# A sum written with a pointer scalar, and one weight tile turned in an exchange of extrema

## What was changed

It does four things. The sum of the two extrema in `parameters` is written as `tensor_scalar` with the second operand as a pointer to a column, in place of `tensor_tensor`. The small operation behind the third exchange (column 7 of `aqp[:, 2]`) and the one behind the fourth (column 7 of `aqp[:, 3]`, now with a pointer scalar too) are issued behind the first large operations that follow, and are not waited for one by one. In the third exchange TensorE turns one more down weight between the transpose and the spreading product. ScalarE copies that weight and rounds another ahead of its wait for the parameters; the later calls in the sigmoid loop are counted on by one, so that the loop holds one copy and one rounding less.

```diff
@@ ScalarE
             weight_high(2 * FT + AHEAD + 2)
             round_weights(2 * FT + AHEAD + 4)
             a.activation(warm[:, :], nh[:, 0:1], ACT.Sigmoid)
+            weight_high(2 * FT + AHEAD + 3)
+            round_weights(2 * FT + AHEAD + 5)
             a.wait_ge(par_ready, 3)
...
-                if 0 < i < FT - 2 - AHEAD:
-                    weight_high(2 * FT + AHEAD + i + 2)
-                if 0 < i < FT - 4 - AHEAD:
-                    round_weights(2 * FT + AHEAD + i + 4)
+                if 0 < i < FT - 3 - AHEAD:
+                    weight_high(2 * FT + AHEAD + i + 3)
+                if 0 < i < FT - 5 - AHEAD:
+                    round_weights(2 * FT + AHEAD + i + 5)
@@ TensorE
-            def spread(k):
+            def spread(k, between=None):
                 pe.wait_ge(ext_ready, k + 1)
                 pe.transpose(bank(7)[0:2, 0:P], ext[:, :], ident[:, :]).then_inc(ext_t, 1)
+                if between:
+                    between()
                 pe.wait_ge(row_ready, k + 1)
...
-            spread(2)
+            spread(2, lambda: weight_transposes(2 * FT + AHEAD + 3))
...
-                if 2 * FT + AHEAD + 3 + u < NCH:
-                    weight_transposes(2 * FT + AHEAD + 3 + u)
+                if 2 * FT + AHEAD + 4 + u < NCH:
+                    weight_transposes(2 * FT + AHEAD + 4 + u)
@@ VectorE
-                own.link(tt(s, ext[:, 0:1], ext[:, 1:2], ALU.add))
+                own.link(ts(s, ext[:, 0:1], ext[:, 1:2], ALU.add))
...
             parameters(2, FT, 1.0, lambda: up_int(FT - 1))
-            own.link(ts(aqp[:, 2, 7:8], aqp[:, 2, 3:4], 2.0 ** -16, ALU.mult))
...
             for i in range(3):
                 gate_front(i)
+            own.mark(ts(aqp[:, 2, 7:8], aqp[:, 2, 3:4], 2.0 ** -16, ALU.mult))
...
             parameters(3, FT, aqp[:, 2, 7:8], lambda: k_mean(4))
-            own.link(tt(aqp[:, 3, 7:8], aqp[:, 3, 3:4], aqp[:, 1, 3:4], ALU.mult))
...
             product_int(0)
+            own.mark(ts(aqp[:, 3, 7:8], aqp[:, 3, 3:4], aqp[:, 1, 3:4], ALU.mult))
```

## The program it belongs to

```python
def act_qdq(x, bits=16):
    qmax = 2 ** bits - 1
    mn = jnp.minimum(jnp.min(x), 0.0)
    mx = jnp.maximum(jnp.max(x), 0.0)
    scale = jnp.maximum((mx - mn) / qmax, 1e-12)
    zp = jnp.clip(jnp.round(-mn / scale), 0, qmax)
    q = jnp.clip(jnp.round(x / scale) + zp, 0, qmax)
    return (q - zp) * scale
...
xq = act_qdq(x)
up = act_qdq(jnp.einsum('bsh,ih->bsi', xq, wu))
gate = act_qdq(jnp.einsum('bsh,ih->bsi', xq, wg))
sig = fixed_qdq(jax.nn.sigmoid(gate), sigmoid_scale)
gate = act_qdq(gate * sig)
o = act_qdq(gate * up)
return jnp.einsum('bsi,hi->bsh', o, wd)
```

## Where the time went without the edit

| | before |
|---|---|
| median of 3 runs | 846.35 us (846.0 to 847.76) |
| profiled execution, time / span | 843.38 us / 841.6 us |
| TensorE (PE) busy | 773.6 us (92%) |
| VectorE (DVE) busy | 616.1 us (73%) |
| ScalarE (ACT) busy | 534.5 us (64%) |
| GpSimd (POOL) busy | 460.8 us (55%) |

### One profiled run, no edit

How to read it: one execution, slowest core, us unless ns; L and a number is a source line. 1 busy time by engine, 2 the same in 40 slices (tenths; PEclk the granted TensorE clock), 3 DMA queues, 4 the chain that set the end, 5 groups by cost and what they waited for, 6 DMA issues and landing times.

```text
span 841.6 us, 13984 instructions
## 1 busy us (share of the span) xinstructions
PE 773.6 (92%) x4155; PEld 402.9 (48%) x4155; DVE 616.1 (73%) x1343; ACT 534.5 (64%) x996; POOL 460.8 (55%) x482
## 2 busy tenths in 40 slices
PE   0899989849879799999999999999999999999997
PEld 0345544424434355555555555555555565444443
DVE  6998878898975767667667766766766857765665
ACT  4869867788872566666666656666566647455551
POOL 1989957645635465565565565565565244334441
PEclk9999999979989999999999999999999999999999
DMA  8322332000020501311101111101100012233221
GB/s 327 113 88 76 88 101 76 1 0 1 1 100 1 174 8 43 126 52 50 50 6 44 50 50 50 50 0 50 50 0 0 1 39 76 76 113 110 77 75 50
DMA packets 13352, 51.38 MB, mean 61 GB/s; under 512 B 2033, under 2 KB 2289, under 8 KB 10498
## 3 DMA queue, kind: packets, MB, share of 16 engines
q1 hardware_dynamic: 13314, 50.90, 17.8%
HBM read 49.85 MB, written 1.05 MB: 60 GB/s over the span
## 4 chain that ended last, share of the span: by engine, by line
PE 72%; DVE 11%; POOL 6%; ACT 5%; issue 5%; DMA 1%; SPq 0%; DVEq 0%; POOLq 0%; ACTq 0%
PE ps L1014 21%; PE ps L1015 20%; PE ps L1016 20%; PE ps L1252 6%; ACT arena L651 3%; DVE arena L1398 3%; DVE arena L1395 3%; PE ps L1222 2%; POOL arena L461 1%; DVE arena L1392 1%; POOL arena L453 1%; POOL rk L483 1%; POOL arena L487 1%; PE ps L1069 1%; DMA nw<-in_norm_w 1%
## 5 line engine op out<-in xcount | busy, mean ns | idle before, releaser
L1014 PE MATMUL ps<-arena 128*128 128x512 f16 (+2 forms) x1020 | 381.6, 376 | 17.7 <-DVE arena L1398 7.8
L1015 PE MATMUL ps<-arena 128*128 128x512 f16 (+2 forms) x1020 | 380.9, 375 | 0.0
L1016 PE MATMUL ps<-arena 128*128 128x512 f16 (+2 forms) x1020 | 380.6, 375 | 0.0
L651 ACT ACTIVATE arena<-arena 128x512 f16<-128x512 f32 (+11 forms) x270 | 193.8, 735 | 67.5 <-POOL arena L575 28.2
L651 ACT ACTIVATE arena<-ps 128x512 f16<-128x512 f32 (+3 forms) x258 | 146.7, 627 | 105.0 <-PE ps L1016 75.1
L1014 PEld LDWEIGHTS ps<-arena 128*128 128x128 f16 (+1 forms) x1020 | 100.2, 98 | 130.4 <-issue 19.0
L601 POOL TENSOR_SCALAR arena<-arena,rden 128x512 f32<-128x512 f32 x128 | 88.9, 694 | 134.3 <-DVE rden L1742 125.5
L1016 PEld LDWEIGHTS ps<-arena 128*128 128x128 f16 (+1 forms) x1020 | 100.3, 98 | 116.8 <-issue 3.5
L1015 PEld LDWEIGHTS ps<-arena 128*128 128x128 f16 (+1 forms) x1020 | 100.2, 98 | 102.3 <-issue 2.7
L1727 DVE CUSTOM_DVE_ANT_0 arena<-ps,arena 128x512 f32<-128x512 f32 x128 | 85.0, 686 | 59.1 <-PE ps L1016 58.8
L1392 DVE TENSOR_TENSOR arena<-ps,arena 128x512 f16<-128x512 f32 x161 | 104.5, 683 | 18.7 <-ACT arena L651 18.2
(11 more groups left out here) (139 smaller groups left out, 761.3 us busy)
## 6 DMA issues: line engine op xcount, KB each, us to landing
arena<-in_moe_w SPq DMA_DIRECT2D x18, 768.0 KB, 4.3
arena<-in_ffn_w SPq DMA_DIRECT2D x33, 256.0 KB, 2.7
arena<-in_wq SPq DMA_DIRECT2D x8, 1024.0 KB, 4.8
arena<-in_wo SPq DMA_DIRECT2D x8, 1024.0 KB, 4.9
arena<-in_kv_w SPq DMA_DIRECT2D x4, 1024.0 KB, 5.7
arena<-in_ctx SPq DMA_DIRECT2D x1, 2048.0 KB, 9.2
arena<-in_ctx_t SPq DMA_DIRECT2D x2, 1024.0 KB, 14.4
arena<-in_x SPq DMA_DIRECT2D x1, 1024.0 KB, 4.9
```

Source lines behind the costliest of these rows:

```text
L651: return a.activation(out_, in_, ACT.Copy, scale=scale, bias=bias)
L1014: pe.matmul(out_, lhs[0], rhs[0], start=first, stop=False)
L1015: pe.matmul(out_, lhs[0], rhs[1], start=False, stop=False)
L1016: return pe.matmul(out_, lhs[1], rhs[0], start=False, stop=last)
```

## A guess before measuring

The prediction took ScalarE to be nearly full in the sigmoid loop's first part and VectorE in its second. Terms of 0.9, 1.2, 0.9 and 0.3 made 3.3 us, taken as 3.1, giving 843.2 us, range 841.3 to 845.9.

## Timing with the edit

About level: a run takes 0.46% less time than it did.

The kernel after takes 842.88 us (median of 5 runs, 841.04 to 844.79) where the kernel before takes 846.35 us (5 runs, 845.69 to 848.44). The ratio is 0.9954 with a 95% interval of 0.9932 to 0.9976, so it is faster by 0.24 to 0.68%, some 3.5 us by the medians. The forecast was 843.2 us.

The account below looks back on a forecast made before the run.

Parts of the forecast that it names:

- the third exchange: Exchange before the first gate tile: 0.73 us from the shorter sum plus 0.2 from moving a small operation, entered as 0.9.
- the loop: Sigmoid loop: ScalarE loses 1.86 us of work, part comes back through transposes and GpSimd, entered as 1.2 us.
- the first exchange: First exchange: the same saving from the sum as in the third, counted half, entered as 0.3 us.
- the fourth: Fourth exchange: as much from the sum as in the third, plus 0.2 us from a moved small operation, entered as 0.9.
- VectorE's spare time in the first part: First part of the sigmoid loop: VectorE has 3.3 us to spare; what this part gives back shifts everything behind it.
- ScalarE's 1.86 us of work: A copy of 0.58 and a rounding of 1.28 us fit into ScalarE's 3.34 us wait before its first sigmoid.
- the two things that the prediction expected to come back: In the loop: the earlier copy waits for its transposes, about 0.6 us, and GpSimd works beside VectorE's first gate tiles.
- The opposite case: Third exchange and loop: slow transposes delay spreading, GpSimd stretches gate tiles, about 848.5 us; slower by over 0.2% had 0.07.
- The sum of the extrema in the third exchange: Third exchange: the sum falls from 0.95 to about 0.22 us, 0.73 less on the path to the first gate tile.
- The two moved small operations: Third and fourth exchange: issuing them behind larger operations takes another 0.2 us, an estimate, off each.

## Looking back

### Why the prediction was right, and where its steps were not

**The main cause.** The kernel got 3.5 us faster (846.35 to 842.88 us) mainly because one more weight is turned and copied, and another one rounded, before the sigmoid loop starts. VectorE works in order, and in the first part of that loop it stood idle for 3.34 us, 3.20 of them waiting for ScalarE's copies of the weights whose low halves it had to form (1.78, 0.95 and 0.47 us). With the copy made ahead the idle time is 0.14 us, and the loop takes 29.44 us in place of 31.57. That is 2.1 us and not 3.2, as VectorE was busy 1.08 us longer in the same part (11.13 us in place of 10.05), for the most part where its operations ran beside GpSimd's. The rest of the loop, 18.2 us in which VectorE is busy without a break, kept its length in every kernel, so it simply starts earlier. With this weight move alone (turn, copy and rounding) the loop took 28.95 us and the kernel 843.41 us against 846.18, a ratio of 0.9966 with an interval of 0.9949 to 0.9983.

**The total was right.** Forecast were 843.2 us and a chance of 0.71 for faster; measured are 842.88. By a trace of the kernel before that went through the stretch ahead of the change at the same clock, the stages give 3.1 us: third exchange (from the reduction of the extrema to the first gate tile) 3.30 to 3.17 us, loop 31.57 to 29.44, fourth exchange 4.57 to 3.75, and the stretch from there to the first tile of the down sum 61.91 to 61.92. But the terms behind that total were off, in both directions: the third exchange was put at 0.9 us and gave 0.13, the loop at 1.2 and gave 2.1, the first exchange at 0.3 and gave nothing, the fourth at 0.9 and gave 0.82. That these came to 3.3 against 3.1 measured is in part luck.

**The loop: right in place, too small, and for a reason that holds only in part.** The prediction said that VectorE's spare time in the first part is what can be given back and that all behind it shifts. That is what the runs show. It took the gain as ScalarE's 1.86 us of work less what waiting for the transposes takes back, 1.2 us; measured are 2.1. This step failed in its reason. With the rounding alone moved ahead, 1.28 us less for ScalarE in the loop, the loop fell by 0.2 us only (31.36), and the kernel took 846.48 us against 845.66. With the transposes alone moved it did not fall at all (31.55). With transposes and the copy of 0.58 us it fell by 1.6 us (29.96), and with the rounding as well by 2.6 us (28.95). What counts first is not how much work ScalarE is rid of, but which result VectorE is waiting for. Once that wait was gone, what counted was how often VectorE met GpSimd: with transposes and copy a small VectorE operation started inside one of GpSimd's and took 0.98 us in place of 0.17, and the early rounding took that meeting away. Of the two things that the prediction expected to come back, one did: three gate tiles took 2.19 us beside GpSimd in place of 1.46. ScalarE did wait for transposes, 0.34 and 0.76 us, but VectorE's idle time of 0.14 us shows that this cost it next to nothing. The opposite case, that the four transposes would run slowly and the loop end later, did not come: they took 0.62 us at full clock (1.00 over the 1.2 us behind the reduction).

**The sum of the extrema in the third exchange: mis-sized.** This step failed. Forecast was 0.73 us, from one trace in which the operation took 0.95. In a second trace of the same kernel it took 0.16. With the sum changed alone the exchange took 3.35 us against 3.30, and the kernel 845.47 us, a ratio of 0.9990 with an interval of 0.9976 to 1.0004. The 0.95 us was a wait for a GpSimd operation that had begun 0.12 us before. The minimum of 159 ns in the row of before was the sign of it: an operation of a fixed shape that takes either 159 or 926 ns and more is waiting for something, and how often it does is not read from one execution. The change in this exchange was 0.13 us, not 0.9. Beside the weight move the sum may earn more: with that move but without the new sum the row met GpSimd twice (0.86 and 0.63 us) and the exchange took 4.62 us; with both it took 3.57, of which the loop took 0.49 back. The kernels' times do not show it (843.41 and 843.51 us). The first of these meetings goes back to TensorE's clock, which had fallen when it spread the extrema (0.58 us in place of 0.38), so that the sum started 0.20 us later; with the transposes alone moved the clock stayed full, and the sum took 0.16 us.

**The first exchange: missed.** Counted was 0.3 us, where half of 0.73 is 0.37; measured is nothing (4.68 and 4.67 us). The sum got 0.72 us shorter, and the last operation of the same row, which also reads two columns as tensors, went from 0.21 to 0.92 us: it now met GpSimd's next operation.

**The fourth exchange (from the next reduction to the first product tile): right in size, 0.82 us for a forecast of 0.9, with other parts and by luck.** Of it the sum brought 0.18 us (0.39 to 0.21), the small operation that no longer stands ahead of the first tile 0.19, and 0.46 came from TensorE, which reached its transposition 1.04 us after the reduction in place of 1.50. That last part was in no term of the forecast, and it cannot be put down to the change: in the other trace of the kernel before, TensorE took 0.95 us to get there, and in the other kernels between 0.27 and 1.73. With the rounding alone or the transposes alone moved, and the sum as it was, the exchange took 3.50 and 3.51 us.

**The two moved small operations: borne out** at 0.2 us each as far as the traces show it (0.19 in the fourth exchange; in the third, 1.34 us from the sum to the first tile against 1.53 with the weight move and the sum alone). They were not run by themselves.

**What stays open.** The times of one kernel spread over 3.8 to 7.5 us in 12 runs, so parts under 1 us are read from single traces, one of each kernel. The two measures do not agree in detail: from the reduction of the third exchange to the down sum the weight move alone gave 1.4 us by its trace (101.35 to 99.91) and 2.8 by the medians of the kernel, and with the sum added 3.4 (97.97) and 2.2. What a shorter fourth exchange is worth stays open too: with the transposes alone moved it was 1.06 us shorter, and 0.99 us was given back in the stretch up to the first tile of the down sum, where TensorE's first twelve products took 5.27 us in place of 4.68 at the lower clock.

### What to carry to other kernels

Where several engines hand tiles on in order, look in the stage for the engine that has idle time first and none later, and ask for which single result it stands still: moving that result ahead gave 1.6 us for 0.58 us of work, moving more than twice as much work by itself gave 0.2, and 1.0 when it came on top. Do not count the whole idle time as the gain: 3.2 us of it gave 2.1, as the engine then met another one on its way. Read an operation whose times fall into two groups as a wait, and take a second trace before its long time is entered as a gain. And when a wait for another engine is removed from one operation of a row, look at the next one that reads its operands in the same way, as it may take the wait over whole.

### What the runs showed of the hardware

**VectorE and GpSimd.** A VectorE operation that reads two tensors from SBUF and starts inside a GpSimd operation on a whole tile (128x512) ended with it: the sum of 128x1 at 0.86, 0.87 and 0.95 us in place of 0.16, and the last operation of the row at 0.63 and 0.92 in place of 0.21. Inside a GpSimd operation of 128x4 it did not wait: in all six traces with the old sum the one in the fifth exchange took 0.16 us, though it started 0.07 to 0.08 us into such an operation of 1.01 us. The sum as tensor_scalar with a pointer scalar took 0.21 us from 50.80 on, in the middle of a GpSimd operation of 50.38 to 51.71. Large tensor_scalar tiles (128x512, f32 to int32) do wait: three took 2.19 us with GpSimd's operation starting 0.10 us behind the first, 1.46 without one. So does one of 128x4: 0.98 us in place of 0.17, started 0.09 us into a GpSimd operation. The Trainium skill, SBUF — State Buffer, section Who interferes with whom, says that a VectorE instruction with two SBUF inputs contends with a GpSimd instruction that reads SBUF, that one with at most one such input outside the two-port modes does not, that tensor_scalar can enter such a mode, and that whichever starts first holds the shared ports to its end. The traces of operations on whole tiles agree, down to who waits: the sum that started 0.01 us ahead of GpSimd's division took 0.16 us. Beside GpSimd's operation of 128x4 they show no wait of a two-tensor sum, and there the measurement decides.

**TensorE's clock differs between executions of one kernel.** Behind the second exchange the mean granted clock of six microseconds was 1.00 in one trace of the kernel before and 0.72 in the other, with TensorE busy 1.33 of the 4 us ahead of it in both. That made 1.7 us between the second and the third exchange. The Trainium skill, TensorE: Matmul & The Clock Gate, section Part 1: The HAM clock gate (the "warmup" mystery), says that the number of matmuls at the low clock varies from run to run of one kernel; the two traces agree. A change of 0.4% can't be judged by one pair of traces: here the spans of that pair were 841.6 and 841.4 us, while the medians differ by 3.5. Much of the spread within a kernel goes with this clock: of 29 runs of the kernel before on one chip, the 7 with a mean granted clock of 0.978 took 847.8 us on average and the 4 with 0.984 took 843.1.
